# First period of the mix phase: one mix product ahead of the next batch's statistics, half of the low weights ahead of the second mix, two filling products left out

## The diff under test

It touches three places. In VectorE's period 0, the receptance mix (xr) of batch 1 is put ahead of the wait for the remaining rows and of the statistics of batch 2 (`begin(2)`), behind which it stood. In VectorE's first channel mix, the first half of the low weights is made before the shifted difference of xn2T instead of between the two mixed rows. At the end of the attention phase, the two filling products in front of `order_tokens` are left out.

```diff
             for n in range(EARLY, GROUPS):
                 place_tokens(nc, pe, route, n)
-            wait_warm(2)
             order_tokens(nc, pe, route)
...
             def first_mix_channel():
+                low_weights(0)
                 dve.wait_ge(t_emptied, round_xn2(0) + 1)
                 m2.round(0)
                 m2.link(nc.vector.tensor_tensor(dT[:], xn2T[:, :, 1:N + 1], xn2T[:, :, 0:N], ALU.subtract))
                 mixed(xn2T, ((xfk, "f_time_mix_k"),), 0, mix2_ready, 0)
-                low_weights(0)
                 mixed(xn2T, ((xfr, "f_time_mix_r"),), 0, mix2_ready, 1)
                 low_weights(1)
...
                 if static(b, 0):
+                    mixed(xnT, ((xr, "time_mix_r"),), 1, mix_ready, 2)
                     dve.wait_ge(x_in[2], 16 * (B - 2))
                     begin(b + 2)
-                    mixed(xnT, ((xr, "time_mix_r"),), 1, mix_ready, 2)
```

## The program it belongs to

```python
x = L0_attn_a_x                                        # (8, 512, 256) float32
x = x + attn_a(layernorm(x), ...)                      # linear attention and a convolution
x = x + ffn(layernorm(x), ...)                         # 8 experts, top 2: sorted tokens, gathered, added back
x = x + attn_b(layernorm(x), ...)                      # the "mix" phase, below
x = x + ffn(layernorm(x), ...)                         # the experts again

def attn_b(x, ...):
    xn = layer_norm(x, ln1_w, ln1_b); lx = time_shift(xn)
    k = (xn * time_mix_k + lx * (1.0 - time_mix_k)) @ w_key
    v = (xn * time_mix_v + lx * (1.0 - time_mix_v)) @ w_value
    r = (xn * time_mix_r + lx * (1.0 - time_mix_r)) @ w_recept
    x = x + wkv(exp(time_decay), time_first, k, v) * sigmoid(r) @ w_output
    xn2 = layer_norm(x, ln2_w, ln2_b); lx2 = time_shift(xn2)
    fk = (xn2 * f_time_mix_k + lx2 * (1.0 - f_time_mix_k)) @ f_w_key
    fr = (xn2 * f_time_mix_r + lx2 * (1.0 - f_time_mix_r)) @ f_w_recept
    return x + sigmoid(fr) * (square(relu(fk)) @ f_w_value)
```

## Where the time went without the edit

| | |
|---|---|
| device time, median of 3 runs (range) | 1412.31 us (1410.61 to 1412.87) |
| the profiled execution's own time; its span | 1410.74 us; 1409.0 us |
| mean granted TensorE clock | 0.968 of full speed |
| busy: TensorE, VectorE, ScalarE, GpSimd | 95%, 64%, 49%, 45% |
| TensorE busy and granted clock, 655 to 660 us | 2.66 of 5 us, 1.00 |
| 660 to 665 us | 3.24 of 5 us, 1.00 |
| 665 to 669 us | 0.28 of 4 us, 0.78 |
| 669 to 672 us | 3.00 of 3 us, 0.50 |
| 672 to 675 us | 3.00 of 3 us, 0.65 |
| 675 to 680 us | 5.00 of 5 us, 1.00 |
| ScalarE, the copy of the placed tokens (L410) | starts at 247.57 us, takes 0.28 us |
| TensorE, the ordering product (L577): its weight load; itself | 247.9 us for 0.298 us; 248.30 us for 0.26 us |

### One profiled run, no edit

How to read it: one execution, slowest core, us unless ns; L and a number is a source line. 1 busy time by engine, 2 the same in 40 slices (tenths; PEclk the granted TensorE clock), 3 DMA queues, 4 the chain that set the end, 5 groups by cost and what they waited for, 6 DMA issues and landing times. The chain is left out here.

```text
span 1409.0 us, 27926 instructions
## 1 busy us (share of the span) xinstructions
PE 1337.1 (95%) x7613; PEld 1128.8 (80%) x7614; DVE 902.7 (64%) x2172; ACT 684.2 (49%) x1543; POOL 628.2 (45%) x583
## 2 busy tenths in 40 slices
PE   6999998899999999976999999998979999999997
PEld 4999987788888888833787778777868888888886
DVE  5777889444444444458988898887864444444443
ACT  4576756233333333355587668766643333333332
POOL 4767663355555555424222222222223555555553
PEclk9999997899999999988999999999989999999999
DMA  8575854566665333370000000000327666633332
GB/s 277 210 269 195 292 218 136 181 163 160 160 164 110 57 57 56 46 227 0 1 16 31 0 30 30 30 1 31 121 65 216 160 164 166 162 71 56 57 53 42
DMA packets 100873, 157.84 MB, mean 112 GB/s; under 512 B 10256, under 2 KB 60688, under 8 KB 100816
## 3 DMA queue, kind: packets, MB, share of 16 engines
q1 hardware_dynamic: 73120, 118.67, 24.7%
q0 software_dynamic: 27264, 37.82, 16.7%
q10 hardware_dynamic: 432, 0.66, 0.2%
HBM read 95.89 MB, written 61.21 MB: 111 GB/s over the span
## 5 line engine op out<-in xcount | busy, mean ns | idle before, releaser
L1428 POOL DMA_INDIRECT out_x<-second_y,second_add_token x71 | 112.6, 1586 | 153.1 <-DMA out_x<-second_y,second_add_token 104.9
L1428 POOL DMA_INDIRECT x_rows<-first_y,first_add_token x70 | 111.2, 1589 | 148.0 <-DMA x_rows<-first_y,first_add_token 114.8
L1419 POOL DMA_INDIRECT xs<-normed_rows,gather_token x140 | 138.4, 989 | 44.9 <-issue 40.3
L1523 DVE TENSOR_TENSOR first_hT_lo<-bank,first_hT_hi 128x512 fp32r<-128x512 f32 x71 | 49.1, 692 | 160.0 <-ACT first_hT_hi L1456 160.0
L1523 DVE TENSOR_TENSOR second_hT_lo<-bank,second_hT_hi 128x512 fp32r<-128x512 f32 x71 | 49.1, 692 | 157.8 <-ACT second_hT_hi L1456 157.8
L172 PE MATMUL bank<-ring,first_xT_hi 128*128 (+1 forms) x284 | 118.7, 418 | 0.1
L172 PE MATMUL bank<-ring,second_xT_hi 128*128 (+1 forms) x284 | 118.7, 418 | 0.1
L174 PE MATMUL bank<-ring,second_xT_lo 128*128 (+1 forms) x284 | 112.7, 397 | 0.0
L174 PE MATMUL bank<-ring,first_xT_lo 128*128 (+1 forms) x284 | 112.5, 396 | 0.0
L173 PE MATMUL bank<-ring,second_xT_hi 128*128 (+1 forms) x284 | 112.4, 396 | 0.0
L173 PE MATMUL bank<-ring,first_xT_hi 128*128 (+1 forms) x284 | 112.2, 395 | 0.0
(11 more groups left out here) (472 smaller groups left out, 3903.8 us busy)
## 6 DMA issues: line engine op xcount, KB each, us to landing
ring<-split_weights SPq DMA_DIRECT2D x192, 256.0 KB, 3.0
a_wraw<-in_L_ffn_w SPq DMA_DIRECT2D x21, 512.0 KB, 6.4
split_weights<-a_whi SPq DMA_DIRECT2D x21, 512.0 KB, 2.6
split_weights<-a_wlo SPq DMA_DIRECT2D x21, 512.0 KB, 3.5
normed_rows<-xg SPq DMA_DIRECT2D x16, 528.0 KB, 3.3
x_rows<-x SPq DMA_DIRECT2D x8, 512.0 KB, 7.1
x<-x_rows SPq DMA_DIRECT2D x8, 512.0 KB, 6.0
out_x<-x SPq DMA_DIRECT2D x8, 512.0 KB, 3.2
```

The source lines that it names most:

```text
L1419: nc.gpsimd.indirect_dma_start(xs[q][:], None, normed_dram[:], bass.IndirectOffsetOnAxis(ap=gather_token[q][:], axis=0)).then_inc(loaded[q ...
L1428: nc.gpsimd.indirect_dma_start(x_dram[:], bass.IndirectOffsetOnAxis(ap=add_token[q][:], axis=0), y[q], None, compute_op=ALU.add).then_inc( ...
L1523: nc.vector.tensor_tensor(hT_lo[par][:].rearrange("p k t -> p (k t)"), th_bank[par][:], hT_hi[par][:].rearrange("p k t -> p (k t)").bitcas ...
```

## Forecast, written ahead of the run

The prediction took TensorE to bound the mix phase. It summed 1.35 us from period 0 and 0.1 us from the fillers to 1.45 us, so 1410.9 us, range 1408.6 to 1412.8.

## Measured

The edit hardly moved the run time (-0.21%).

| | before | after |
|---|---|---|
| device time, median of 20 runs (range) | 1410.53 us (1407.72 to 1412.88) | 1407.74 us (1404.71 to 1411.72) |
| profiled execution: its time; its span | 1410.74; 1409.0 us | 1408.44; 1406.7 us |
| mean granted TensorE clock | 0.968 | 0.966 |

The ratio is 0.9979, with a 95% interval of 0.9972 to 0.9986: 2.96 us less (1.97 to 3.95). The median of before over 20 runs lies 1.78 us under that of the three runs known ahead, 1412.31 us.

The account below looks back on a forecast made before the run.

Parts of the forecast that it names:

- The receptance product 1.8 us earlier: Period 0, TensorE: the product behind the receptance mix was to start some 1.8 us earlier, at about 656.9 us.
- the difference 1.35: Period 0, VectorE: the shifted difference of xn2T was to start 1.35 us earlier, at about 663.4 us.
- the first key product 1.35: Period 0, TensorE: the key products were to start at about 667.35 us instead of 668.72.
- the low weights would fill a wait of VectorE: Period 0: the first half of the low weights, 1.15 us, was to fill VectorE's 2.51 us wait.
- the fall to cost as much as before: Before period 0's key products: TensorE idles about 6 us, its clock falls to 1.2 GHz, at unchanged cost.
- What is saved in period 0 reaches the end: Mix phase: TensorE is nearly always busy from 690 us, so period 0's saving, 1.35 us, should reach the end.
- The fillers, 0.1 us: End of attention phase: without the 1.16 us of fillers the ordering product starts at about 248.2 us instead of 248.30.
- The clock rival: Fillers' place or period 0: full speed returns several microseconds later, for about 1414.5 us; chance of slower 0.05.
- GpSimd held up beside the mix: Period 0: GpSimd's short steps, now beside the mix, may be held up, taking back half a microsecond.

## Afterwards

### Why the prediction was right in its path and wrong in its size

The kernel became 2.96 us faster (1.97 to 3.95), by a ratio of 0.9979; 1.45 us had been forecast, and the forecast time of 1410.9 us, with its range down to 1408.6, lay above the 1407.74 us measured. Of the 3.2 us between those two times, 1.8 are the base: it was the median of three runs, 1412.31 us, and over twenty runs it is 1410.53. The other 1.4 are a gain forecast at half its size. From 1410.53 us the same forecast would have been 1409.1 us, and the same range would have gone down to 1406.8 and held the measured time; so the base was the larger part of the miss, and it was known from three runs only.

**The main cause.** The receptance mix, made ahead of the third batch's statistics, lets TensorE start the receptance product 1.8 us earlier, and all that hangs on it. With that edit alone the distance from the period's value product to the transposes behind the key products fell by 2.68 us (29.81 to 27.13), to the end of the mix by 1.79 us (393.42 to 391.63), and the time by 1.7 us (0.4 to 3.0), of the 2.96 measured for all three edits. With the low weights moved alone the end of the mix came 0.26 us earlier and the time did not change measurably (ratio 0.9989 to 1.0007); with the fillers left out alone 0.22 us were saved and again nothing was measured.

**The receptance product 1.8 us earlier, the difference 1.35, the first key product 1.35.** The path was right, and the sizes were a little short: they came 1.83, 1.46 and 1.61 us earlier. That the low weights would fill a wait of VectorE was right too; the profile named them as what TensorE waited 5.47 us for, but ScalarE's high part of xfk ended 0.04 us ahead of them, and with the low weights alone moved the key product gained 0.15 us.

**The granted clock falls to its lower level in the idle stretch, and "the fall to cost as much as before".** This is the step that failed, together with the base. The clock did fall, but 2.4 us behind the end of the last transposes instead of 4.0, and both times it came back 6.8 us later. So more of the slow spell lay in the idle stretch, and 3.55 us of key products ran at 1.2 GHz instead of 5.36. That gave 0.80 us more. Why the fall moved by more than the work is not shown. With the idle stretch filled by 26 products the clock stayed at full speed and the transposes came 0.64 us earlier still; then ScalarE, busy with the norm of the next batch, was the next to be waited for. The Trainium skill, in "TensorE: Matmul & The Clock Gate", Part 1, says that "the default state is throttled, and activity releases the throttle", with two levels; by that rule, the trace agrees: 0.50 and 1.00 are the only levels, and no idle stretch meant no fall.

**What is saved in period 0 reaches the end.** Only with changes, since the clock's later low spells also cost something else than before, a term that the prediction put at nothing. The 2.41 us saved by the transposes behind the key products were there until period 6. Another low spell near 980 us then began earlier against the work, and 0.49 us were gained. At the hand-over to the experts 1.18 us were lost: before, the clock recovered for 3.4 us (1042.72 to 1046.14 us) just when the last tokens are placed, and after, it stayed low from 1036.94 to 1054.02 us, so the placing products took 1.86 instead of 1.05 us. That makes 1.71 us at the end of the mix, where all four executions with the mix ahead and period 0 unfilled are alike (391.45 to 391.71 us, against 393.16 to 393.42). Up to there the clock had added 0.80 and 0.49 us and taken 1.18, so that 1.71 us lies near the 1.35 forecast by luck.

**Behind the mix the clock gave again.** In three of those four executions the lower level ended 8.3 to 8.6 us behind the last step of the hand-over, against 10.3 to 10.4 us without the mix ahead, and the experts' first transposes of hidden rows came at 11.9 to 12.0 us, against 12.8 to 13.3 (the 13.3 with gathered rows that landed some 0.6 us later). Half of the 1.8 us is 0.9, and the transposes came 0.9 us earlier or more. In the fourth execution, of the same kernel as one of the three, the clock stayed low until 12.0 us and the transposes came at 13.9 us; there too the gathered rows landed some 0.7 us later.

**The fillers, 0.1 us.** The ordering product waits for a ScalarE copy and its own weight load, as forecast; 0.22 us were saved. The clock rival, a later return to full speed, did not come: the clock returned 3.7 to 4.7 us behind the first filling product of the experts with the two products in place and 3.9 to 4.4 us without them.

**GpSimd held up beside the mix.** It was, and it did not count, though narrowly: its first two short steps took 0.53 and 0.60 us beside VectorE's two-input mix, where they had taken 0.23 each beside the statistics. The multiplication at the end of that chain, which had run beside the mix and now ran as VectorE ended the statistics, took 0.20 instead of 0.60. The Trainium skill, in "GPSIMD Engine Reference", section 1, lists the interfaces to SBUF as shared with VectorE, with contention for VectorE's instructions that have two inputs in SBUF; the trace agrees, with 0.53 and 0.60 us against 0.23. The chain from statistics to shift grew from 2.52 to 2.79 us, and the transposes still followed TensorE's own receptance product: they started at 661.44 us, and the norm that they read was complete at 661.38 us.

**What stays open.** From the period's value product to the experts' first transposes of hidden rows it is 403.4 to 403.7 us in three executions with the mix ahead and 406.0 to 406.7 without, 2.8 us less on average; with 0.22 us for the fillers that is 3.0 us, the measured 2.96. With the fourth execution (405.5 us) it is 2.3 us and 2.5. How often the clock behaves as in the fourth, four traces do not tell. Behind those transposes nothing of the change is seen: to TensorE's last product it is 342.3 us in seven of eight executions (344.0 with the low weights alone), and from there to the end 7.1 to 8.3 us. Nor is it settled what the low weights ahead are worth beside the mix: with both edits of period 0 and the fillers kept the time was 4.8 us less (3.1 to 6.5, six runs), with the mix ahead alone 1.7 (0.4 to 3.0), but the traces of the two kernels differ by 0.1 us over the stretch named first (403.42 and 403.55 us).

### What to carry to other kernels

An operation that the bounding engine waits for belongs ahead of preparations for a later batch on the engine that makes both; look for a wait behind which the same engine did something not yet needed. When a change moves work against an idle stretch, read where the slow spell of TensorE's clock will lie on the work as well as how long the wait is: here that was worth 0.8 us one way and 1.2 us the other, against the 1.6 us of the move itself. A base from a few runs can miss by more than the change is worth: here it was 1.8 us against a forecast of 1.45. What the list of waits names is only the last releaser; another may stand right beside it, and taking the named one away then gains nothing.

### What the runs showed of the hardware that was not expected

The moment at which the granted clock falls need not be random against the work. Over seven executions of six kernels, the low spell of period 0 began within 0.34 us of one place with the mix ahead and within 0.30 us of another, 3.5 us later, without it, although the receptance product had moved by only 1.83 us; each time it lasted 6.8 us. With the idle stretch filled it did not occur. The end of a low spell can still differ between two executions of one kernel: behind the end of the mix it came 8.6 us after the ordering product in one and 12.0 in the other, and the work behind it moved by 2.0 us, some 0.7 of which is a later landing of gathered rows.
